# Two attention stages: matmuls of bf16 in 64-row tiles, two heads at a time

## The edit

All nine products no longer share one contraction. The buffers Q and K of a quad have two halves of 64 partitions, one for each of two pairs of heads (e), and two planes in their columns (n). Plane 0 holds the first eight products (64 rows), plane 1 the ninth, the three rows of the maximum, and zeros. A score is made in two accumulating passes, one for each plane; the matmul for a maximum uses plane 0 alone. Loads of a quad are split into such halves and planes, 16 in the first attention and 36 in the second for a quad, not 6 and 18. Matmuls of e = 0 and e = 1 follow one another and lie in different rows of the array. The causal mask is added by two 64-row matmuls. The banks stay four for scores, three for maxima and one for values. Value matmuls follow their scores two groups later, not one, with four sets of weights, not two; the list has maxima before and after a group's four scores, not between them. Zeros are written to plane 1 at the start.

```diff
 PARTS = 3
 PRODUCTS = PARTS * PARTS * D
+QUAD = 4
+PAIRS = QUAD // 2
+HALF_ROWS = P // 2
+MAX_PRODUCTS = HALF_ROWS // D
 MROW = 96
-KROWS = MROW + PARTS
-QUAD = 4
+MAX_ROW = 32
+ONES_ROW = MROW - PARTS * PARTS * D
 QUADS = HEADS // QUAD
 KB = T // P
 HT = T // HEADS
 VW = D + 1
 NEG = -1.0e30
 SCORE_SLOTS = 4
-WEIGHT_GROUPS = 2
+WEIGHT_GROUPS = 4
+LATE = 2
 MAX_SLOTS = 3
...
+def plane(buf, rows, e, n):
+    return buf[HALF_ROWS * e + rows.start:HALF_ROWS * e + rows.stop, n * PAIRS * T:(n + 1) * PAIRS * T]
+def product_rows(n):
+    return (0, n * D) if n < MAX_PRODUCTS else (1, (n - MAX_PRODUCTS) * D)
+def causal_runs(part):
+    first = PARTS * part
+    inside = min(PARTS, MAX_PRODUCTS - first)
+    return [(first, inside)] + ([(first + inside, PARTS - inside)] if inside < PARTS else [])
+LOADS_CAUSAL = 2 * 2 * sum(len(causal_runs(i)) for i in range(PARTS))
+LOADS_FULL = 2 * 2 * PARTS * PARTS
 def load_quad(sp, Q, K, qk_parts, loaded, causal, b, q, split=range(PARTS)):
     for i in split:
-        if causal:
-            rows = slice(PARTS * D * i, PARTS * D * (i + 1))
-            q_src, k_src = [part[:, :, bass.ds(b, 1), QUAD * q:QUAD * (q + 1), :] for part in qk_parts]
-            sp.dma_start(Q[q][rows, :], q_src[i:i + 1].rearrange("r d b h t -> r d (b h t)")
-                         .broadcast_to([PARTS, D, QUAD * T])).then_inc(loaded[q], 16)
-            sp.dma_start(K[q][rows, :], k_src.rearrange("r d b h t -> (r d) (b h t)")).then_inc(loaded[q], 16)
-            continue
-        for j in range(PARTS):
-            rows = slice((PARTS * i + j) * D, (PARTS * i + j + 1) * D)
-            for buf, part in ((Q[q], qk_parts[0][i]), (K[q], qk_parts[1][j])):
-                src = part.rearrange("h (d g) t -> d h (g t)", d=D)[:, bass.ds(b * HEADS + QUAD * q, QUAD), :]
-                sp.dma_start(buf[rows, :].rearrange("p (j t) -> p j t", t=T), src).then_inc(loaded[q], 16)
+        for e in range(2):
+            if causal:
+                q_src, k_src = [part[:, :, bass.ds(b, 1), QUAD * q + PAIRS * e:QUAD * q + PAIRS * (e + 1), :]
+                                for part in qk_parts]
+                for n, count in causal_runs(i):
+                    to, row = product_rows(n)
+                    rows, j = slice(row, row + count * D), n - PARTS * i
+                    sp.dma_start(plane(Q[q], rows, e, to), q_src[i:i + 1].rearrange("r d b h t -> r d (b h t)")
+                                 .broadcast_to([count, D, PAIRS * T])).then_inc(loaded[q], 16)
+                    sp.dma_start(plane(K[q], rows, e, to), k_src[j:j + count].rearrange("r d b h t -> (r d) (b h t)")
+                                 ).then_inc(loaded[q], 16)
+                continue
...
-            heads = min(QUAD, CHUNK // n) if n != 3 * P else 1
-            for j in range(0, QUAD, heads):
-                units.append((j, heads, qt, half, n, causal and CHUNK * half + n == keys))
+            pairs = PAIRS if n * PAIRS <= CHUNK else 1
+            for x in range(0, PAIRS, pairs):
+                for e in range(2):
+                    units.append((e, x, pairs, qt, half, n, causal and CHUNK * half + n == keys))
...
-    lead = 0.34 if causal else 0.22
-    lag = 6 if causal else 4
+    lead = 0.38 if causal else 0.28
     groups = [(h, kb) for h in range(2) for kb in key_blocks(causal, h)]
-    first_half = QUAD * sum(h == 0 for h, _ in groups)
+    half = sum(h == 0 for h, _ in groups)
     costs = [CHUNK - (max(0, P * kb - CHUNK * h) if causal else 0) for h, kb in groups]
     units = max_units(causal)
     at = [0.0]
     for u in units:
-        at.append(at[-1] + u[1] * u[4] + 40)
+        at.append(at[-1] + u[2] * u[5] + 60)
     at = [x / at[-1] for x in at]
     steps, done, turn_at = [], 0.0, None
     following = [(by, k, at[k] + by - 1 - lead) for by in (1, 2) for k in range(len(units))]
     following = [f for f in following if f[0] <= ahead and 0 <= f[2] < 1]
     for g, (h, kb) in enumerate(groups):
-        for j in range(QUAD):
-            s = QUAD * g + j
-            steps.append(("scores", h, kb, j))
-            done += costs[g] / (QUAD * sum(costs))
-            while following and following[0][2] < done - 1e-9:
-                by, k, _ = following.pop(0)
-                steps.append(("max", by, k))
-                if by == 1 and k == len(units) - 1:
-                    turn_at = s + lag
-            if s == turn_at:
-                steps.append(("turn_max", 1))
-            if previous and s == 9:
-                steps.append(("turn_out", 1, 1))
-            if project and s in (12, 14):
-                steps.append(("turn_batch", (s - 12) // 2))
-            if project and s in (17, 19):
-                steps.append(("project", (s - 17) // 2))
-            if s == first_half + 9:
-                steps.append(("turn_out", 0, 0))
-        if g >= 1:
-            steps.append(("weigh",) + groups[g - 1] + (0,))
+        if g >= LATE:
+            steps.append(("weigh", g - LATE, 0))
         elif previous:
-            steps.append(("weigh",) + groups[-1] + (1,))
-    assert not following and (turn_at is None or turn_at < QUAD * len(groups))
+            steps.append(("weigh", len(groups) + g - LATE, 1))
+        if previous and g == 2:
+            steps.append(("turn_out", 1, 1))
+        if g == half + 2:
+            steps.append(("turn_out", 0, 0))
+        if project and g in (3, 4):
+            steps.append(("turn_batch", g - 3))
+        if project and g in (5, 6):
+            steps.append(("project", g - 5))
+        if g == turn_at:
+            steps.append(("turn_max", 1))
+        done += costs[g] / sum(costs)
+        now = []
+        while following and following[0][2] < done - 1e-9:
+            by, k, _ = following.pop(0)
+            now.append(("max", by, k))
+            if by == 1 and k == len(units) - 1:
+                turn_at = g + 2
+        steps += now[:len(now) // 2]
+        for x in range(PAIRS):
+            steps.append(("scores", h, kb, x))
+        steps += now[len(now) // 2:]
+    assert not following and (turn_at is None or turn_at < len(groups))
...
+        def weight_slot(unit):
+            return unit % (QUAD * WEIGHT_GROUPS)
...
-                    _, h, kb, j = step
+                    _, h, kb, x = step
                     n = CHUNK - behind(h, kb)
-                    act.wait_ge(b_ready, b * (QUADS * U) + (r * U + unit + 1))
-                    if j == 0:
+                    if unit == QUAD * (G_HALF + LATE - 1):
+                        copy_out(rnd, b, r, 0, 0)
+                    if unit == QUAD * (LATE - 1) and rnd.base:
+                        copy_out(rnd, b, r, 1, 1)
+                    if x == 0:
                         act.wait_ge(c_done, b * (QUADS * G) + (r * G + unit // QUAD + 1))
-                    act.activation(weights[:, unit % (QUAD * WEIGHT_GROUPS), 0:n],
-                                   psB[:, unit % SCORE_SLOTS, 0:n], ACT.Exp, scale=SCALE
-                                   ).then_inc(exp_done, 1)
-                    if unit == QUAD * (G_HALF + 1):
-                        copy_out(rnd, b, r, 0, 0)
-                    if unit == QUAD and rnd.base:
-                        copy_out(rnd, b, r, 1, 1)
-                    unit += 1
+                    for _ in range(2):
+                        act.wait_ge(b_ready, b * (QUADS * U) + (r * U + unit + 1))
+                        act.activation(weights[:, weight_slot(unit), 0:n], psB[:, unit % SCORE_SLOTS, 0:n],
+                                       ACT.Exp, scale=SCALE).then_inc(exp_done, 1)
+                        unit += 1
...
-                        j, heads, qt, half, n, diagonal = units[k]
-                        for jj in range(heads):
-                            to = bank[:, jj * n:(jj + 1) * n]
-                            mm = pe.matmul(to, span(Q[q], MROW, j + jj, P * qt, P),
-                                           span(K[q], MROW, j + jj, CHUNK * half, n), start=True, stop=not diagonal)
-                            if diagonal:
-                                mm = pe.matmul(to[:, n - P:n], ident_bf, mask, start=False, stop=True)
+                        e, x, pairs, qt, half, n, diagonal = units[k]
+                        if diagonal:
+                            rows = slice(HALF_ROWS * e, HALF_ROWS * (e + 1))
+                            to = bank[:, 0:pairs * n].rearrange("p (x n) -> p x n", n=n)
+                            for low, columns in ((True, P), (False, HALF_ROWS)):
+                                pe.matmul(to[:, :, n - columns:n],
+                                          halves[rows, HALF_ROWS:HALF_ROWS + P] if low else halves[rows, 0:P],
+                                          mask[rows, 0 if low else 1, P - columns:P].unsqueeze(1)
+                                          .broadcast_to([HALF_ROWS, pairs, columns]),
+                                          start=low, stop=False, skip_group_check=True)
```

(137 more changed lines are left out.)

17 lines of the change are left out of this document (10 added, 7 removed).

## The program it belongs to

```python
x = x + attn_a(layernorm(x)); x = x + ffn(layernorm(x))
x = x + attn_b(layernorm(x)); x = x + ffn(layernorm(x))      # x: (4, 1024, 128) f32

# attn_a: 16 heads of 8 features, rotary embedding, causal
att = einsum('bhtd,bhsd->bhts', q, k) * 8 ** -0.5
att = softmax(where(causal, att, finfo.min))
y = einsum('bhts,bhsd->bhtd', att, v).transpose(0, 2, 1, 3).reshape(B, T, C) @ w_proj
# attn_b: 16 heads of 8 features, biases, one rotation for all positions, not causal
scores = einsum('bhqd,bhkd->bhqk', q, k) / sqrt(8)
o = einsum('bhqk,bhkd->bhqd', softmax(scores), v) -> (b, t, 128) @ wo.T + bo
# ffn: 8 experts, the top 2 of a router, relu squared
```

## Baseline

| what | before |
|---|---|
| time, median of 3 runs | 1759.72 us (1757.4 to 1764.96) |
| profiled execution | 1756.03 us, span 1754.3 us |
| TensorE busy | 1633.8 us (93%) |
| VectorE busy | 1372.9 us (78%) |
| ScalarE busy | 1161.5 us (66%) |
| GpSimd busy | 308.3 us (18%) |
| first attention, scores | from 100-140 us to 580-600 us |
| second attention, scores | from 860-880 us to 1600-1620 us |

### Its profile

How to read it: one execution, slowest core, us unless ns; L and a number is a source line. 1 busy time by engine, 2 the same in 40 slices (tenths; PEclk the granted TensorE clock), 3 DMA queues, 4 the chain that set the end, 5 groups by cost and what they waited for, 6 DMA issues and landing times. The chain is left out here.

```text
span 1754.3 us, 36892 instructions
## 1 busy us (share of the span) xinstructions
PE 1633.8 (93%) x10112; PEld 679.3 (39%) x10112; DVE 1372.9 (78%) x3158; ACT 1161.5 (66%) x2360; POOL 308.3 (18%) x781
## 2 busy tenths in 40 slices
PE   6599999999999899855999999999999999998998
PEld 3334443444443376631233233233323333322766
DVE  6698887878887378765988888788888888861787
ACT  4427766767767777651277776677667776778776
POOL 4613333323333201141020000000000000000110
PEclk9889999999999999985699999999999999999999
DMA  6421111111110000077411111122212111100000
GB/s 193 132 59 36 52 31 50 38 44 46 31 55 5 1 1 0 1 103 143 76 21 25 25 26 23 30 29 29 30 31 29 27 23 22 18 2 1 13 18 18
DMA packets 94840, 67.48 MB, mean 38 GB/s; under 512 B 59012, under 2 KB 81668, under 8 KB 92036
## 3 DMA queue, kind: packets, MB, share of 16 engines
q1 hardware_dynamic: 94640, 65.09, 18.5%
HBM read 47.50 MB, written 17.56 MB: 37 GB/s over the span
## 5 line engine op out<-in xcount | busy, mean ns | idle before, releaser
L1074 DVE TENSOR_REDUCE ab_maxima<-ab_psA 128x1 f32<-128x512 f32 x1024 | 640.3, 683 | 89.6 <-PE ab_psA L1133 88.4
L1042 ACT ACTIVATE ab_weights<-ab_psB 128x512 f32<-128x512 f32 x1024 | 537.0, 605 | 245.7 <-PE ab_psB L1175 241.7
L1042 ACT ACTIVATE aa_weights<-aa_psB 128x512 f32<-128x512 f32 (+3 forms) x768 | 329.4, 497 | 166.7 <-PE aa_psB L1175 163.3
L1074 DVE TENSOR_REDUCE aa_maxima<-aa_psA 128x1 f32<-128x512 f32 (+3 forms) x608 | 368.2, 656 | 82.4 <-PE aa_psA L1136 44.8
L1133 PE MATMUL ab_psA<-K,Q 96*128 96x512 bf16 x1024 | 407.3, 399 | 22.8 <-DVE ab_maxima L1056 21.5
L1175 PE MATMUL ab_psB<-Q,K 99*128 99x512 bf16 x1024 | 383.4, 383 | 4.9 <-issue 4.6
L1195 PE MATMUL ab_psO<-ab_weights,ab_values 128*9 128x512 f32 x2048 | 270.1, 596 | 2.7 <-ACT ab_out_T L1026 1.3
L1133 PE MATMUL aa_psA<-K,Q 96*128 96x512 bf16 (+3 forms) x768 | 239.4, 339 | 14.1 <-DVE aa_maxima L1056 11.4
L1175 PE MATMUL aa_psB<-Q,K 99*128 99x512 bf16 (+3 forms) x768 | 222.3, 332 | 6.0 <-issue 5.5
L1175 PEld LDWEIGHTS ab_psB<-Q,K 99*128 99x128 bf16 x1024 | 98.7, 98 | 306.2 <-ACT ab_weights L1042 214.2
L993 POOL TENSOR_SCALAR_AFFINE_SELECT aa_weights<-aa_weights 128x128 f32<-128x128 f32 x512 | 144.2, 292 | 304.0 <-ACT aa_weights L1042 296.6
(11 more groups left out here) (146 smaller groups left out, 1448.6 us busy)
## 6 DMA issues: line engine op xcount, KB each, us to landing
Q<-q_parts_a SPq DMA_DIRECT2D x48, 192.0 KB
K<-k_parts_a SPq DMA_DIRECT2D x48, 192.0 KB
Q<-q_parts_b SPq DMA_DIRECT2D x144, 64.0 KB
K<-k_parts_b SPq DMA_DIRECT2D x144, 64.0 KB
q_parts_a<-qk_split SPq DMA_DIRECT2D x24, 128.0 KB, 2.7
k_parts_a<-qk_split SPq DMA_DIRECT2D x24, 128.0 KB, 2.3
q_parts_b<-qk_split SPq DMA_DIRECT2D x24, 128.0 KB, 2.9
k_parts_b<-qk_split SPq DMA_DIRECT2D x24, 128.0 KB, 3.2
```

Of the source, the lines that this page charges most:

```text
L1042: act.activation(weights[:, unit % (QUAD * WEIGHT_GROUPS), 0:n], psB[:, unit % SCORE_SLOTS, 0:n], ACT.Exp, scale=SCALE).then_inc(exp_done, 1)
L1074: dve.tensor_reduce(maxima[:, s].rearrange("p (j t) h -> p j t h", t=KB)[:, j:j + heads, qt, half:half + 1], bank[:, 0:heads * n].rearrang ...
```

## Measured

Change in run time: -3.1%.

The changed kernel takes 1702.88 us (median of 4 runs, 1701.24 to 1707.62) against 1758.56 us for the kernel before beside it. The ratio is 0.9685, with a 95% interval of 0.9649 to 0.9721: 3.1% faster, about 56 us. The profiled execution has a span of 1705.9 us, against 1754.3 us.

A forecast was written before the change was run, and what follows sets the result against it. The prediction took TensorE to bound both attentions. Of about 175 us it would shed (113 in the second attention, 63 in the first), 60%, 105 us, was counted on, giving 1657 us, range 1595 to 1730.

The forecast's parts named there:

- The bound and the mechanism: Both attention stages: TensorE bounds them; maximum matmuls on 64 rows let two heads stream at once, dropping two of four slots.
- The 113 us that TensorE was to shed in the second attention: Second attention: two of four maximum slots of 0.22 us fall away per group; 256 groups times 0.44 is 113 us.
- the mean share, 83% of 755 us: Second attention: VectorE, 83% busy, would be full once the stage, some 755 us long, had shrunk by 125 us.
- The 63 us that TensorE was to shed in the first attention: First attention: maxima fill 576 slots of 512 columns; half of them at 0.22 us fall away, 63 us.
- Values two groups late take waits for weights away: Value matmuls: coming two groups late, they remove waits for weights; no size given.
- Two heads' maxima overlap only if both banks are free: Maximum matmuls: an in-order TensorE waiting for psA banks loses part of the saving; no separate size given.
- 60%, 105 us: Whole kernel: the part of TensorE's saving of about 175 us counted on to reach the end.
- the 175 that TensorE was to shed: Both attentions: TensorE's total saving, about 175 us, not all of it reaching the end.
- The few us at the start: Start of the kernel: clearing Q and K and more loads give back a few us.
- The strongest other way, tiles that don't run at once, about 2110 us: Both attentions: second score passes add 225 and 127 us, nothing saved; any slowdown over 0.5% given 0.09.

## Afterwards

### Why the prediction was right, and where it missed

The forecast was 1657 us, between 1595 and 1730, faster; measured were 1702.88 us against 1758.56 us.

**The bound and the mechanism were right.** TensorE bounded both attentions (busy for 414.43 of 420 us and 691.42 of 700 in the kernel before), and the halves of the array stream at once. This is the main cause of the measured gain: with the maximum matmuls of all heads put in one half, all else in place, the kernel took 1805.55 us and not 1702.88, and the plain group of the second attention (four heads and one block of keys, with nothing but scores, maxima and values) 2.81 us and not 2.47. The Trainium skill, TensorEngine Tiling (Array Packing), section Key Properties, says that different tiles can load weights and multiply in parallel; the trace agrees, with two matmuls of 512 columns done within 0.39 us.

**The 113 us that TensorE was to shed in the second attention were an upper bound, not what came.** The forecast took two slots of 0.22 us, 0.44 us, off each group. VectorE's four maxima need 2.47 us, and that stopped the plain group at 0.36 us less. With maxima over half of the columns it went on to 2.38 us, 0.45 less, so TensorE did shed the 0.44. The forecast had named VectorE as the next limit but took its room from the mean share, 83% of 755 us. In a plain group of 2.83 us it was already busy for 2.47, 87%. The stage needs VectorE for other work too: the group that also normalises an output took 3.29 us before and takes 3.23 now. In one of them VectorE makes no maxima from 1294.27 to 1295.19 us, while it waits for the transposes, divides and multiplies; that this sets the length of such a group is argued, not shown. At the end of a batch, where two groups transpose and two project the output, a round took 54.0 us and takes 53.3. In all 58.3 us came of the 113. The Trainium skill, TensorEngine Tiling (Array Packing), section PSUM Bottleneck, warns that copying out of PSUM may become the bottleneck after a 4x speedup of TensorE. Here it did after a far smaller one: with the plain group down from 2.83 to 2.47 us, VectorE, which reads its maxima from PSUM, is busy for 95% of 900 to 1500 us.

**The 63 us that TensorE was to shed in the first attention, with 60% of them expected to reach the end, did not come; this is the step that missed most.** The stage took 474.3 us and takes 475.4. Kept to one half of the array its maxima made it 509.5 us, so sharing them gave 34.1 us here, and the rest of the change took them back. Its plain round (one quad of four heads, away from the turn of a batch) went from 29.3 to 28.8 us where 3.9 us had been counted off. Three things took the rest, and runs show their sizes:
- GpSimd, which the forecast left out. The new list of steps puts the last maximum of the next quad ahead of a group of diagonal weights, whose upper triangles GpSimd clears. So GpSimd splits those maxima into bf16 parts first, and TensorE waits 1.24 us once a round. Without the clearing a round took 27.5 us, 1.3 less, and the stage 454.2 us, 21.2 less. With the split put after that group's clearing, as in the kernel before, the stage took 464.1 us: that wait was gone, but now the transpose of the split maxima waited.
- VectorE: with maxima over half of the columns a round was 27.8 us, 1.0 less, and the stage 456.0 us.
- TensorE itself: with the clearing left out and the maxima over half of the columns at once, a round was 26.7 us, with TensorE busy throughout, and only 2.6 below the 29.3 of before, not 3.9. What makes up the missing 1.3 us stays open. There are now 1536 score passes where there were 768 score matmuls, and 768 mask matmuls where there were 512, but short score passes by themselves cost no more: four matmuls of 128 columns took 0.40 us in the kernel before, and the eight passes for them take 0.40 us in the changed one:

```profile
379.61 0.40 PE L1175 MATMUL aa_psB<-Q,K 99*128 99x128 bf16 x4
...
350.84 0.40 PE L1238 MATMUL aa_psB<-Q,K 64*128 64x128 bf16 x8
```

Eleven plain rounds did get shorter, by 0.5 us each. That this doesn't show in the stage is due above all to one round at the turn of a batch: it took 36.5 us before, at a granted clock of 0.95 (from 362.2 us), and takes 40.0 us at 0.87 (from 365.4 us). Why the clock is lower there is not shown.

**"Values two groups late take waits for weights away" had nothing to work on.** TensorE's order has the values of a group behind the scores of the next one in both kernels, and the weights were ready in time already. In the second attention of the kernel before, ScalarE ended the four weights of a group at 1146.43 us, and their values started at 1148.54:

```profile
1144.37 2.06 ACT L1042 ACTIVATE ab_weights<-ab_psB 128x512 f32<-128x512 f32 x4 [1.00 <-PE ab_psB L1175]
```

With the maxima kept to one half and all else of the change in place, that stage took 746.5 us against 741.5 before. The four sets of weights and the new places of the maxima weren't tried by themselves.

**"Two heads' maxima overlap only if both banks are free" holds, but such pairs aren't needed for the gain.** In the changed kernel two maximum matmuls take 0.39 us with both banks free, and 0.81 us where the second waits 0.51 us until VectorE has read its bank:

```profile
1295.51 0.81 PE L1193 MATMUL ab_psA<-K,Q 64*128 64x512 bf16 x2
1295.93 0.09 PEld L1193 LDWEIGHTS ab_psA<-K,Q 64*128 64x128 bf16 x1 [0.51 <-DVE ab_maxima L1125]
```

With neighbouring maxima put in the same 64 rows, so that they can't pair, the kernel took 1707.49 us, within 5 us of the changed one: the other half runs scores meanwhile.

**"60%, 105 us" was too much.** The gain is 56 us, about a third of the 175 that TensorE was to shed. That it lies in the range is owed to the second attention alone, where 58.3 us is about half of the 113; at the same 60% the first was to give 38 us and gave none, and the range was wide enough to hold that all the same. The few us at the start are there: the first value matmul starts 6.6 us later. The first maximum matmul starts at 88.5 us and not 85.3; the rest is added in the maxima of the first quads, where the changed kernel ran at the lower clock level for longer (granted clock 0.61 against 0.76 in 60 to 120 us). How much of the 6.6 us is due to the clock and how much to the new kernel's loads and masks, no run shows.

**The strongest other way, tiles that don't run at once, about 2110 us,** did not come. When the maxima alone were kept to one half the kernel was at 1805.55 us.

### What to carry to other kernels

Take the room of the next engine from the repeated group that fills the stage, not from its mean share over the stage: here four maxima of 0.62 us in a group of 2.83 said 0.36 us of gain, where the mean share allowed the full 0.44. When a change reorders a list that all engines walk, look through the orders of the engines with little work too; GpSimd, busy for a third of the first attention, cost it 21 us, and putting two of its tasks back in their old order returned 11. And where an experiment is to stop two parts of the array from overlapping, give all the work to one part; changing the order doesn't do it.

### What the runs showed of the hardware

- The two 64-row halves of the array take their work independently, and not in program order between them. With neighbouring maxima in the same rows a score matmul of one half started at 1291.34 us, 0.22 us ahead of a maximum matmul of the other half that the program puts before it. The total per half counts. With eight slots of 0.22 us in one half and four in the other the group took 2.81 us; with six in each, and VectorE's maxima made short, it took 2.38 us.
- So one counter that both halves raise doesn't tell which work is done. In the same run the trace has the counter of finished scores go up at 1292.17 us, while the second pass of the first score in the program ends at 1292.36 by its record; so it went up for a score of the other half, whose second pass had started at 1291.56.
- Two 64-row matmuls of 512 columns in different halves took 0.39 us together, the same as one of 96 or 99 rows, and the next could start 0.23 us behind them. Two passes of 64 rows over both halves thus took no longer than one of 99 rows: eight passes of 128 columns took 0.40 us, like four matmuls before.
